# Key products per head in four row groups of TensorE, in place of block-diagonal keys

### Which function is being tuned?

```python
# B=16 sequences, N=512 rows, F=512 features, H=16 heads of dh=32, M=20 key rows, two directions d
self_feat = vcq @ W_self.T + b_self                      # (B, N, F)
for d in range(2):
    kv = self_feat[:, :20]
    qh = (self_feat @ Wq.T + bq).reshape(B, N, H, dh)
    kh = (kv @ Wk.T + bk).reshape(B, 20, H, dh)
    aff = jnp.einsum('bnhd,bmhd->bnhm', qh, kh) * (1.0 / np.sqrt(dh))
    aff = jnp.where(mask, aff, NEG) + label_bias
    w = jax.nn.softmax(aff, axis=-1)
    out_t = jnp.einsum('bnhm,bmf->bnhf', w, kv)
    output = output + einsum('bnhf,hgf->bnhg', out_t, Wout) + bout
return v + relu(output)
```

### Which lines change?

The block-diagonal tile `bd` and the copies that fill it are gone. Each of the eight products of a chunk becomes four, one per head h, with the 32 rows of that head as contraction and 40 columns (two sequences by 20 key rows), each head in a PSUM bank of its own. A chunk is one step that waits for all four banks of the chunk before; the eviction of a unit is done in two instructions of 320 columns in place of one of 640, on ScalarE and on VectorE. The order of evictions and some other work in the queues is moved accordingly.

```diff
-        bd = sb("bd", [P, GD, 2, H4, M])
...
-        def g_part(g, u):
+        def g_part(g, u, h):
+
             f, k = u // G2, u % G2
-            return g[:, f].rearrange("p b (g e) -> p g b e", g=HG)[:, 2 * k:2 * k + 2]
-
-        def g_bank(u):
-            return aff[:, u % G2, :, 0:SH].rearrange("p g (b e) -> p g b e", b=2)
+            return g[:, f].rearrange("p b (g h e) -> p h b g e", g=HG, h=H4)[:, 2 * k + h]
+
+        def g_bank(u, h):
+            return aff[:, u % G2, h, 0:SH].rearrange("p (b g e) -> p b g e", b=2, g=HG)
...
                     if between is not None and c == KEYS[f]:
-                        for k in range(G2):
-                            key_products(between, G2 * f + k)
-
-            def key_products(pair, u, first=False):
-                f, k = u // G2, u % G2
-                if u == 0:
-                    pe.wait_ge(s_bd, pair + 1)
-                if u < 2 and not first:
-
-                    pe.wait_ge(s_z, pair * (2 * T) - 1 + u)
-                if u >= 2:
-                    pe.wait_ge(s_gl, pair * GU + (u - 1))
-                for hg in (2 * k, 2 * k + 1):
-                    for d in range(D):
-                        mm = nc.tensor.matmul(aff[:, k, hg % 2, 0:SH].rearrange("p (b h d m) -> p b h d m", b=2, h=H4, d=D)[:, :, :, d],
-                                              wq[:, hg, d, f * P:(f + 1) * P], bd[:, hg * D + d], start=True, stop=True)
+                        key_products(between, f)
+
+            def key_products(pair, f, first=False):
+
+                if f == 0:
+                    pe.wait_ge(s_khin, pair * 16 + 16)
+                if f == 0 and not first:
+
+                    pe.wait_ge(s_z, pair * (2 * T))
+                if f >= 1:
+                    pe.wait_ge(s_gl, pair * GU + G2 * f)
+                for g in range(GD):
+                    for h in range(H4):
+                        r = slice(h * DH, (h + 1) * DH)
+                        mm = nc.tensor.matmul(aff[:, h // 2, h % 2, 0:SH].rearrange("p (b g m) -> p b g m", b=2, g=GD)[:, :, g],
+                                              wq[r, g // D, g % D, f * P:(f + 1) * P], khc[r, :, g], start=True, stop=True)
                 mm.then_inc(s_g, 1)
...
-            def k_blocks(pair):
...
             def evict_g(pair, u):
-                act.wait_ge(s_g, pair * GU + (u + 1))
-                nc.scalar.activation(g_part(gh, u), g_bank(u), ACT.Copy).then_inc(s_gh, 1)
+                act.wait_ge(s_g, pair * FC + (u // G2 + 1))
+                for h in range(2):
+                    hi = nc.scalar.activation(g_part(gh, u, h), g_bank(u, h), ACT.Copy)
+                hi.then_inc(s_gh, 1)
...
                 for t in range(T):
+                    if next_g and t == T - 1:
+                        evict_g(i + 1, 0)
+                        evict_g(i + 1, 1)
...
             def g_low(pair, u):
                 dve.wait_ge(s_gh, pair * GU + (u + 1))
-                nc.vector.tensor_tensor(g_part(gl, u), g_bank(u), g_part(gh, u).bitcast(F32), ALU.subtract).then_inc(s_gl, 1)
+                for h in range(2):
+                    lo = nc.vector.tensor_tensor(g_part(gl, u, h), g_bank(u, h), g_part(gh, u, h).bitcast(F32), ALU.subtract)
+                lo.then_inc(s_gl, 1)
...
-                total(b, slot, 3)
                 if next_g:
                     g_low(i + 1, 0)
                     g_low(i + 1, 1)
+                total(b, slot, 3)
```

More of the change, by code:

```diff
@@ L152, in build @@
         s_wo, s_wq, s_id = sem("wo_in"), sem("wq_in"), sem("ident_in")
-        s_zero, s_w1h, s_w1l, s_kvh, s_kvl = sem("zeroed"), sem("w1_high"), sem("w1_low"), sem("kvx_high"), sem("kvx_low")
+        s_w1h, s_w1l, s_kvh, s_kvl = sem("w1_high"), sem("w1_low"), sem("kvx_high"), sem("kvx_low")
         s_wkh, s_wkl, s_woh, s_wol = sem("wk_high"), sem("wk_low"), sem("wo_high"), sem("wo_low")
@@ L171, in build @@
                                               sem("sf_low_done2"))
-        s_bd = sem("k_blocks_done")
         s_g, s_gh, s_gl = sem("g_ready"), sem("g_high_done"), sem("g_low_done")
@@ L336, in batch @@
                 if ahead == 2 and slot == 0:
-                    sp.wait_ge(s_bd, i + 1)
+                    sp.wait_ge(s_g, (i + 1) * FC)
                     load_k(i + 1)
@@ L612, in _ @@
             key_products(0, 0, True)
+            self_feat(0, 2)
             key_products(0, 1, True)
-            self_feat(0, 2)
+            values(2, 0)
             key_products(0, 2, True)
+            self_feat(0, 3)
             key_products(0, 3, True)
[L617 to L622, removed]
             values(2, 1)
@@ L779, in _ @@
             labels(0, range(0, L, LG))
-            act.wait_ge(s_zero, 1)
-            k_blocks(0)
             labels(0, range(1, L, LG))
-            value_high(1, 0)
             act.wait_ge(s_cp, 1)
@@ L789, in _ @@
             labels(0, range(2, L, LG))
-            value_high(1, 1)
+            value_high(1, 0)
             evict_g(0, 0)
             evict_g(0, 1)
+            value_high(1, 1)
             edge_terms(0)
-            sf_high(0, 0, 2)
             evict_g(0, 2)
             evict_g(0, 3)
-            value_high(2, 0)
+            sf_high(0, 0, 2)
             evict_g(0, 4)
             evict_g(0, 5)
+            value_high(2, 0)
             sf_high(0, 0, 3)
@@ L814, in batch @@
                 next_g = ahead >= 1 and slot == 1
-                if next_g:
-                    k_blocks(i + 1)
                 if ahead >= 1 and b > 0:
@@ L847, in batch @@
                         sf_high(n, other, f)
-                    if next_g:
+                    if next_g and f >= 1:
                         evict_g(i + 1, G2 * f)
@@ L977, in _ @@
             nc.vector.memset(one[:], 1.0).then_inc(s_one, 1)
-            nc.vector.memset(bd[:], 0.0).then_inc(s_zero, 1)
             for c in range(FC):
@@ L1061, in _ @@
             add_query(0, 0, 1)
-            value_low(1, 0)
             label_mask(0)
@@ L1065, in _ @@
             row_sums(1, 0, xn[:], s_xnin, 16)
-            value_low(1, 1)
+            value_low(1, 0)
             g_low(0, 0)
             g_low(0, 1)
-            label_sum(0, 0)
-            label_sum(0, 1)
+            value_low(1, 1)
             add_query(0, 0, 2)
@@ L1073, in _ @@
             g_low(0, 3)
+            label_sum(0, 0)
+            label_sum(0, 1)
+            g_low(0, 4)
+            g_low(0, 5)
+            value_low(2, 0)
+            add_query(0, 0, 3)
             row_sums(1, 1, xn[:], s_xnin, 32)
             nonzero(1, True)
[L1076 to L1080, removed]
             dve.wait_ge(s_cst, 16)
@@ L1085, in _ @@
             sf_low(0, 0)
+            label_mask(1)
             value_low(2, 1)
```

### What does the profiler show before the change?

The page is one execution under the profiler, slowest core; times in us unless marked ns, Lnnn a source line. Parts: engine busy times, 40 slices in busy tenths (PEclk is TensorE's granted clock), DMA queues, the critical chain, the costliest instruction groups (busy, mean ns, idle before and its releaser), DMA issues.

```text
span 638.0 us, 10099 instructions
## 1 busy us (share of the span) xinstructions
PE 627.8 (98%) x3791; PEld 558.8 (88%) x3791; DVE 525.8 (82%) x736; ACT 387.7 (61%) x713; POOL 433.2 (68%) x400
## 2 busy tenths in 40 slices
PE   9999999999999999999999999999999999999996
PEld 6977898889898898989898898989898898989893
DVE  5896899879797888879797888879796888877666
ACT  5556748757485665757485655757485656753342
POOL 0302388875977587975977587966977587966952
PEclk9999999999999999999999999999999999999999
DMA  9975435945757284835856294835856384835161
GB/s 335 412 260 159 146 92 203 214 163 102 277 92 243 60 250 127 211 133 99 285 107 226 65 251 129 227 116 116 268 122 202 73 257 119 224 120 123 46 142 67
DMA packets 54319, 109.51 MB, mean 172 GB/s; under 512 B 27838, under 2 KB 37822, under 8 KB 47422
## 3 DMA queue, kind: packets, MB, share of 16 engines
q1 hardware_dynamic: 52110, 93.13, 44.4%
q0 software_dynamic: 2160, 15.73, 13.8%
HBM read 88.05 MB, written 20.78 MB: 171 GB/s over the span
## 4 chain that ended last, share of the span: by engine, by line
PE 85%; DVE 8%; POOL 3%; DMA 2%; issue 1%; ACT 1%; SPq 0%; DVEq 0%; POOLq 0%; ACTq 0%
PE aff L531 33%; PE aff L511 10%; PE gen L475 8%; PE gen L476 8%; PE gen L477 8%; PE tp L543 4%; PE aff L475 3%; PE aff L477 2%; PE aff L476 2%; PE aff L588 2%; POOL z L1216 1%; PE gen L543 1%; DVE wol L1015 1%; DMA v_scratch<-z 1%; DVE rsum L880 1%
## 5 line engine op out<-in xcount | busy, mean ns | idle before, releaser
L531 PE MATMUL aff<-gh,sfh 128*128 128x320 f32 x512 | 116.8, 309 | 0.6 <-DVE z L944 0.6
L531 PE MATMUL aff<-gh,sfl 128*128 128x320 f32 x512 | 116.7, 309 | 0.0
L531 PE MATMUL aff<-gl,sfh 128*128 128x320 f32 x512 | 116.7, 309 | 0.0
L1216 POOL TENSOR_TENSOR z<-cb,bx 128x640 f32<-128x640 f32 x64 | 98.8, 1585 | 11.0 <-PE tp L477 10.5
L1209 POOL TENSOR_TENSOR xl<-x,xh 128x512 fp32r<-128x512 f32 x62 | 83.2, 1386 | 33.5 <-DVE wkl L1006 24.0
L475 PE MATMUL gen<-xh,w1h 128*128 128x512 f32 x256 | 105.0, 410 | 0.0
L476 PE MATMUL gen<-xl,w1h 128*128 128x512 f32 x256 | 101.2, 395 | 0.0
L477 PE MATMUL gen<-xh,w1l 128*128 128x512 f32 x256 | 101.2, 395 | 0.0
L1213 POOL TENSOR_TENSOR sfl<-sff,sfh 128x512 fp32r<-128x512 f32 x48 | 61.1, 1286 | 57.3 <-ACT sfh L683 57.3
L832 ACT ACTIVATE z<-z 128x640 f32<-128x640 f32 x64 | 47.3, 739 | 81.9 <-POOL z L1228 79.6
L1228 POOL TENSOR_TENSOR z<-z,mx 128x640 f32<-128x640 f32 x63 | 81.5, 1294 | 14.1 <-DVE mx L946 14.0
(11 more groups left out here) (147 smaller groups left out, 1191.7 us busy)
## 6 DMA issues: line engine op xcount, KB each, us to landing
x<-in_x SPq DMA_DIRECT2D x16, 1024.0 KB, 8.8
xn<-in_xn SPq DMA_DIRECT2D x31, 512.0 KB, 5.4
sff<-in_x POOLq DMA_DIRECT2D x15, 1024.0 KB, 8.7
out_y<-sff SPq DMA_DIRECT2D x15, 1024.0 KB, 4.9
msk<-in_mask SPq DMA_DIRECT2D x17, 880.0 KB, 8.0
cb<-c_scratch SPq DMA_DIRECT2D x16, 320.0 KB, 7.0
nz<-nz_scratch SPq DMA_DIRECT2D x16, 256.0 KB, 3.3
wkT<-in_wkT SPq DMA_DIRECT2D x4, 512.0 KB, 8.7
```

The costliest lines, as they stand in the source:

```text
L531: mm = nc.tensor.matmul(aff[:, t % 2, half, 0:SH], s, g[:, f, slot, half * SH:(half + 1) * SH], start=(f == 0 and i == 0), stop=(f == FC - ...
L1216: nc.gpsimd.tensor_tensor(z[slot][:, t, :].rearrange("p (q e) -> p q e", q=QG), cb[:].rearrange("p (q e) -> p q e", q=QG), bx[:, t].rearra ...
```

### What were the times without the change?

| what | value |
|---|---|
| time, median of 3 (lowest, highest) | 640.5 us (639.99, 643.62) |
| the profiled execution: time, span | 639.92 us, 638.0 us |
| granted TensorE clock, mean over the span | 1.0 of full speed |
| TensorE matmul busy | 627.8 us, 98% |
| TensorE weight load busy (overlaps matmul) | 558.8 us, 88% |
| VectorE, ScalarE, GpSimd busy | 525.8, 387.7, 433.2 us |
| chain that ended last | TensorE 85%, VectorE 8%, GpSimd 3% |

### Did it help?

About level: a run takes 0.43% less time than it did.

| what | before | after |
|---|---|---|
| time, median of 13 runs on either side | 640.75 us | 637.86 us |
| ratio, with its 95% interval | | 0.9957 [0.9948, 0.9966] |
| profiled execution: time, span | 639.92, 638.0 us | 638.61, 636.8 us |
| granted TensorE clock, mean | 1.0 | 0.997 |
| TensorE matmul, weight load busy | 627.8, 558.8 us | 625.5, 547.9 us |

What follows compares the result with a forecast made beforehand. TensorE was taken to bound the kernel: 640.5 us plus 34 for the key products plus 0 to 6 for eviction waits gave about 676. The prediction was 674 us, range 620 to 692, with 0.52 for slower by over 1%.

Steps and rivals of the forecast that it cites:

- TensorE bounds the kernel: Whole kernel: TensorE is busy for 627.8 of the 638.0 us span and holds 85% of the chain that ended last.
- The step that failed: Key products: both records of a call queue in one row group, so a chunk costs 3.4 us in place of 2.34.
- a step costs one load: Key products: with loads in program order, each of a chunk's 32 calls costs about one load step, 0.105 us.
- The case given for the other side: Key products: row groups' loads do not hold one another up, saving 21 us, near 625 us; faster by over 1%: 0.38.
- Its old pace: Key products before the change: 512 records together take 75.5 us, or 147 ns a record, set by 160 columns streaming.
- Its new step: Key products in the other-side case: eight records cost two load steps, 0.21 us in place of 0.293, saving 0.66 a chunk.
- The waits for evictions: Key products waiting for all four banks: 0.4 us in 14 places, +6 us, partly given back by padded key blocks no longer built.
- 34 lost: Key products over all 32 chunks: 1.0 us more for each chunk, +34 us.

### Why was the prediction wrong?

The main cause of the measured outcome is the order of work in the queues of ScalarE and VectorE, which the change moved along with the products. With that order alone, on the old block-diagonal products, the kernel took 637.42 us beside 640.46 before, the full gain (the change as a whole brought 640.75 to 637.86 us). With the row groups alone, in the old order, it took 652.16 us. On top of the new order the row groups are worth nothing: a steady pair of sequences takes 71.38 us in the changed kernel, 71.35 before the change, and 71.29 with the order alone.

The forecast was 674 us, a loss, and the kernel became faster. That 637.86 us lies within the stated range of 620 to 692 is luck: it comes from terms that cancel and from one that the sum did not have.

- "TensorE bounds the kernel, so what counts is what the key products cost it" was right. It was busy for 98% of the span on either side, and each 0.3 us that an experiment put on it or took from it showed in the time.
- The step that failed: both halves (records) of a call go to the same row group one behind the other, so that loads in program order hold one another up and a call costs one load step, 3.4 us for a chunk of 32 calls. The records start in fours instead, within 0.02 us, and the next four 0.11 us later: the 64 records of a chunk take 16 steps of 0.113 us, 1.81 us. Loads into one row group had been seen no closer than 0.10 us, so the four of a step probably belong to four row groups; how the two halves of a call come to lie in different steps, the trace does not show.
- That a step costs one load, about 0.105 us, was close: it took 0.113 us, and with 20 columns in place of 40 a chunk kept its length (1.91 us against 1.92). That the load is what a step waits for is argued from this and from the starts in fours; no run varied the loads. The Trainium skill, page "TensorE: Matmul & The Clock Gate", section "LDWEIGHTS (loading the stationary operand)", says that a 32x128 load takes as long as a 128x128 one, by the columns; the rows agree, with 0.18 us for a load of 32 rows and 0.19 us for one of 128.
- The case given for the other side, in which the row groups' loads do not hold one another up and the kernel takes 625 us, had the loads right and mis-sized the rest. Its old pace, 147 ns a record, was busy time over count; by their starts the records were 136 ns apart. Its new step was 0.105 us and measured 0.113. So a chunk's products gained 0.37 us, not 0.66.
- What neither case had: each stretch of row-group products pays at its ends, since weights are no longer loaded while the product of the other kind runs. By the rows this is 0.31 us a chunk; with chunk 0 of 7 pairs cut in three, 14 more stretches cost 4.4 us, 0.32 us each. Of 0.37 us that a chunk gains, 0.06 remain. A sign of it was in the trace before the change: the first 32-row weight load of other row-group products there had 0.17 us of idle time before it.
- The waits for evictions were sized at 0.4 us in 14 places, 6 us. Measured were 0.28 us in 7, 1.9 us in all, ahead of the last chunk of a pair. They take the 0.06 us of each of the other chunks back. With the subtractions released copy by copy they were gone, and the kernel took 635.54 us.
- The moves of queue entries had no term in the sum at all, and were taken for nothing without a reason. They were part of the diff: a copy that the first key products wait for stood behind one that waited 2.10 us for a DMA, and the eviction of chunk 0 stood behind an exponential. Key products started 0.70 us sooner in the prologue for the first, and in the first pair a wait of 0.47 us went. How the 3.0 us of the order divide among its single moves was not tried.

Taken over all 32 chunks, an estimate from these figures: 11.8 us gained at the products in place of 34 lost, 9.9 lost at the ends, 1.9 lost in waits, so nothing from the row groups, and 3.0 gained by the order; 2.9 were measured.

### What carries over to other kernels?

Packing small products into row groups gains by the step and pays for each change between product shapes: here 16 steps, each 0.02 us shorter than a product was before, against 0.31 us at the ends, so long stretches of one shape are what to look for, not many short ones. A diff that changes products and moves queue entries is two changes, and each needs its own term: here the moves were the whole gain, and the products without the moves a loss. When a unit of work grows, so that more must be evicted before the next may start, release the evicting engine by the piece; this was worth 2.3 us.

### What did the hardware show that was not expected?

The granted clock fell within a kernel that kept TensorE busy. With 20 columns in the row-group products it went from full to 1.2 GHz right behind such a chunk, with matmul records over 5.70 of the 6.00 us before; products of 512 columns then started 0.43 us apart in place of 0.23. With the old queue order and 40 columns it fell after a wait of 2.09 us and the chunk behind it:

```profile
131.75 1.99 PE L511 MATMUL aff<-khc,wq 32*128 32x40 f32 x64 [2.09 <-DVE gl L890]
...
134.82 0.63 PE L476 MATMUL gen<-xl,w1h 128*128 128x512 f32 x1
135.25 0.63 PE L477 MATMUL gen<-xh,w1l 128*128 128x512 f32 x1
```

Two of the pairs of that kernel took 73.8 us where the others took 72.3, so one such fall cost about 1.5 us; with 20 columns it was 1.6. In the profiled execution of the changed kernel the clock fell behind two waits of 1.07 and 1.02 us near the end; the kernel before has waits of 1.07 and 1.01 us there, and its clock did not fall. What decides on a fall was not tried.
